# Later statistics and one-by-one units at the batch boundary of a normalised wavelet reconstruction

## The edit

The statistics of the next batch get a table by unit and range: unit 2 and later stand later in the order of VectorE, the extra records are taken in units 3 and 4 in place of unit 0, and their load is issued at unit 2. The first stage of sums moves from unit 3 to unit 5, the second behind the whole of unit 5, its matmul behind the first range of unit 6. For batches 1 to 3, unit 0's channels alone are woven into the last unit, unit 1's into unit 0; ScalarE's order follows. Unit 0 of batches 1 and 2 multiplies its first three ranges in halves of 64 columns, as the later two.

```diff
-SHIFT_AT = 3
+SHIFT_AT = 5
 SUMS_UNIT = UNITS - 2
-STATS = [(0, 1), (2, 3), (4,), (5,), (6,), (7,), (), ()]
+MORE = UNITS
+STATS = {
+    0: [[(0, j), (1, j)] for j in range(5)],
+    1: [[], [], [(2, 0)], [(2, 1), (2, 2)], [(2, 3), (2, 4)]],
+    2: [[(3, 0)], [(3, 1)], [(3, 2), (3, 3)], [(3, 4), (4, 0)], [(4, 1), (4, 2)]],
+    3: [[(4, 3), (4, 4)], [(MORE, 0), (MORE, 1)], [(5, 0), (MORE, 2)], [(5, 1), (5, 2)], [(5, 3), (5, 4)]],
+    4: [[(MORE, 3), (MORE, 4)], [(MORE, 5), (MORE, 6)], [(MORE, 7), (6, 0)], [(6, 1), (6, 2)], [(6, 3), (6, 4)]],
+    5: [[(7, j)] for j in range(5)],
+}
...
         def c_count(b, k, j):
-            return (b * STRIPS + (0 if k < 2 else k)) * RANGES + (2 * j + k if k < 2 else j) + 1
+
+            return (b * STRIPS + (0 if (b, k) < (0, 2) else k)) * RANGES + (2 * j + k if (b, k) < (0, 2) else j) + 1
...
-                if u == 0 and b + 1 < B:
+                if u == 2 and b + 1 < B:
                     load_extra(b + 1)
...
             def in_halves(b, n, j):
 
-                return b + 1 == B or n + 1 == STRIPS or (b, n) == (0, 0) or j >= 3
+                return b + 1 == B or n + 1 == STRIPS or n == 0 or j >= 3
...
-                    if n == SHIFT_AT and b + 1 < B:
+                    following = b + 1 < B
+                    if n == SHIFT_AT and following:
                         shift_sums(b + 1)
-                    if n == SUMS_UNIT and b + 1 < B:
-                        moment_sums(b + 1)
+                    if b and n == 0:
+                        channels(b, 1, 0)
                     for j in range(RANGES):
+                        if n == SUMS_UNIT and j == 1 and following:
+                            moment_sums(b + 1)
+                        if b and n == 0 and j + 1 < RANGES:
+                            channels(b, 1, j + 1)
                         if (b, n) != (0, 0):
                             rows_columns(b, n, j)
-                        if n + 1 == STRIPS and b + 1 < B:
-
+                        if n + 1 == STRIPS and following:
                             if j == 0:
                                 channel_matrix(b + 1)
-                            for r in ((), (0,), (1,), (2,), (3, 4))[j]:
-                                for k in range(2):
-                                    channels(b + 1, k, r)
+                            else:
+                                channels(b + 1, 0, j - 1)
+                    if n + 1 == STRIPS and following:
+                        channels(b + 1, 0, RANGES - 1)
...
                 for j in range(RANGES):
-                    for k in range(1 if b == 0 else 2):
-                        put_range(b, k, j)
+                    put_range(b, 0, j)
                     keep_first(b, j)
-                for k in range(2, STRIPS):
+                for k in range(2 if b == 0 else 1, STRIPS):
                     for j in range(RANGES):
                         put_range(b, k, j)
...
-            def extra_stats(b):
-                dve.wait_ge(extra_loaded, 16 * (b + 1))
-                for n in range(RE):
-                    ins = record(RA + RB + n, x_extra[:, n * 2 * NE:(n + 1) * 2 * NE])
-                ins.then_inc(extra_used, 1)
+            def extra_stats(b, n):
+                if n == 0:
+                    dve.wait_ge(extra_loaded, 16 * (b + 1))
+                ins = record(RA + RB + n, x_extra[:, n * 2 * NE:(n + 1) * 2 * NE])
+                if n + 1 == RE:
+                    ins.then_inc(extra_used, 1)
...
-                    ahead = n == SUMS_UNIT and following
+                    chain = n == SUMS_UNIT and following
                     for j in range(RANGES):
                         add_range(b, n, j)
                         if (b, n) == (0, 0) and j + 2 < RANGES:
                             put_first(j + 2)
-                        if ahead and j == 2:
+                        if chain and j == 1:
                             variance(b + 1)
+                        if chain and j == 3:
                             scale_matrix(b + 1)
                         if following and n == SUMS_UNIT + 1 and j == 0:
                             matrix_out(b + 1)
-                        if following and (b, n) != (0, 0):
-                            for u in STATS[n]:
-
-                                for piece in (range(2 * j, min(2 * j + 2, RANGES)) if u + 1 == UNITS else (j,)):
-                                    unit_stats((b + 1) * UNITS + u, piece)
-                        if following and n + 1 == SUMS_UNIT and j == 2:
-                            sum_moments(b + 1)
                         if following and n == SHIFT_AT and j == 2:
                             pick_shift(b + 1)
+                        if following and n in STATS and (b, n) != (0, 0):
+                            for u, piece in STATS[n][j]:
+                                if u == MORE:
+                                    extra_stats(b + 1, piece)
+                                else:
+                                    unit_stats((b + 1) * UNITS + u, piece)
...
-                    if n == 0 and following:
-                        extra_stats(b + 1)
-                    if n + 2 == SHIFT_AT and following:
+                    if n + 1 == SHIFT_AT and following:
                         sum_shift(b + 1)
+                    if n + 1 == SUMS_UNIT and following:
+                        sum_moments(b + 1)
```

More of the change, by code:

```diff
@@ L234, in unit_of @@
             b, r = divmod(g, STRIPS * RANGES)
-            return (b, r % 2, r // 2) if r < 2 * RANGES else (b, *divmod(r, RANGES))
+            return (b, r % 2, r // 2) if g < 2 * RANGES else (b, *divmod(r, RANGES))
         def hw_count(b, n, j):
@@ L552, in sum_shift @@
                 dve.wait_ge(recorded, b * UNITS + SHIFT_UNITS)
+                dve.wait_ge(extra_used, b + 1)
                 sum_kinds(1, rec[:, 1:2], SHIFT_UNITS).then_inc(shift_shares_ready, 1)
@@ L643, in _ @@
                 if u == 1:
-                    extra_stats(0)
+                    for n in range(RE):
+                        extra_stats(0, n)
                 if u + 1 == SHIFT_UNITS:
@@ L669, in _ @@
                             matrix_out(b + 1)
-                        if following and (b, n) != (0, 0):
-                            for u in STATS[n]:
-                                for piece in (range(2 * j, min(2 * j + 2, RANGES)) if u + 1 == UNITS else (j,)):
-                                    unit_stats((b + 1) * UNITS + u, piece)
-                        if following and n + 1 == SUMS_UNIT and j == 2:
-                            sum_moments(b + 1)
                         if following and n == SHIFT_AT and j == 2:
                             pick_shift(b + 1)
-                    if (b, n) == (0, 0):
-                        for j in range(RANGES):
-                            for u in STATS[0]:
-                                unit_stats(UNITS + u, j)
-                    if n == 0 and following:
-                        extra_stats(b + 1)
-                    if n + 2 == SHIFT_AT and following:
+                        if following and n in STATS and (b, n) != (0, 0):
[4 more added lines that the diff above has]
+                                    unit_stats((b + 1) * UNITS + u, piece)
+                    if (b, n) == (0, 0):
+                        for of_range in STATS[0]:
+                            for u, piece in of_range:
+                                unit_stats(UNITS + u, piece)
+                    if n + 1 == SHIFT_AT and following:
                         sum_shift(b + 1)
+                    if n + 1 == SUMS_UNIT and following:
+                        sum_moments(b + 1)
 def lay_out(x, core):
```

## The computation

```python
def _gn(v, G=32, eps=1e-5):
    B_, H_, W_, C_ = v.shape
    g = v.reshape(B_, H_, W_, G, C_ // G)
    m = jnp.mean(g, axis=(1, 2, 4), keepdims=True)
    s = jnp.var(g, axis=(1, 2, 4), keepdims=True)
    return ((g - m) / jnp.sqrt(s + eps)).reshape(v.shape)

def _L0_conv_ref(x, h):
    h0 = h[::-1]
    sign = jnp.where(jnp.arange(h.shape[0]) % 2 == 0, -1.0, 1.0).astype(h.dtype)
    h1 = sign * h
    out = x
    for axis in range(1, x.ndim):
        s, w = jnp.split(out, 2, axis=axis)
        out = _recon_axis(s, w, h0, h1, axis)   # upsample by 2, correlate with h0 and h1, add
    return out

x = x + _L0_conv_ref(_gn(x), L0_conv_h)
```

## Where the time went without the edit

| | |
|---|---|
| profiled execution, slowest core | 433.5 us, span 432.0 us |
| spans of the eight cores | 421.1 to 432.0 us |
| TensorE matmuls busy | 361.1 us (84%) |
| VectorE busy | 243.8 us (56%) |
| ScalarE busy | 196.0 us (45%) |
| chain that ended last | PE 64%, issue 9%, DMA 8%, ACT 7% |
| moved by DMA | 120.71 MB, mean 279 GB/s |

### One profiled run, no edit

The page is one execution under the profiler, slowest core; times in us unless marked ns, Lnnn a source line. Parts: engine busy times, 40 slices in busy tenths (PEclk is TensorE's granted clock), DMA queues, the critical chain, the costliest instruction groups (busy, mean ns, idle before and its releaser), DMA issues.

```text
span 432.0 us, 14930 instructions; the slowest of 8 cores (421.1 to 432.0 us)
## 1 busy us (share of the span) xinstructions
PE 361.1 (84%) x6200; PEld 346.1 (80%) x6200; DVE 243.8 (56%) x531; ACT 196.0 (45%) x376; POOL 20.4 (5%) x42
## 2 busy tenths in 40 slices
PE   0000887999899989999999988899999988999996
PEld 0000787999788989898899987899999988999995
DVE  2698647896456517695656519695555422333333
ACT  0010065144444595334446694244447684444471
POOL 0000300000000000000000000000000000000000
PEclk9999999899999999999999999999999999999999
DMA  7999999969999989999999989999996665555325
GB/s 202 328 338 333 317 333 330 331 223 323 287 273 298 266 301 255 327 298 344 312 341 324 348 317 275 323 304 366 332 319 226 198 205 208 222 209 198 149 101 196
DMA packets 17058, 120.71 MB, mean 279 GB/s; under 512 B 2400, under 2 KB 2912, under 8 KB 5344
## 3 DMA queue, kind: packets, MB, share of 16 engines
q1 hardware_dynamic: 12528, 87.25, 65.6%
q0 software_dynamic: 4464, 32.51, 19.0%
HBM read 86.20 MB, written 33.55 MB: 277 GB/s over the span
## 4 chain that ended last, share of the span: by engine, by line
PE 64%; issue 9%; DMA 8%; ACT 7%; SPq 7%; DVE 2%; POOL 1%; ACTq 0%; DVEq 0%; POOLq 0%
PE ps_hw L393 46%; PE ps_c L370 17%; ACT z L456 7%; DMA x_ring<-x 4%; DMA masks_sb<-masks 4%; SPq L268 3%; SPq L270 2%; DVE records L503 1%; DVE resid L632 1%; PE ps_stat L334 0%; SPq L275 0%; SPq L276 0%; PE ps_stat L349 0%; POOL taps_sb L308 0%; SPq L261 0%
## 5 line engine op out<-in xcount | busy, mean ns | idle before, releaser
L456 ACT ACTIVATE z<-ps_c 64x448 f32<-64x448 f32 (+1 forms) x310 | 157.1, 507 | 170.4 <-PE ps_c L370 165.7
L393 PE MATMUL ps_hw<-m_hw,z 128*64 128x112 f32 (+1 forms) x3296 | 225.4, 265 | 8.4 <-issue 8.2
L393 PEld LDWEIGHTS ps_hw<-m_hw,z 128*64 128x64 f32 (+1 forms) x3296 | 214.1, 151 | 14.2 <-issue 10.1
L632 DVE TENSOR_TENSOR resid<-ps_hw,resid 128x496 f32<-128x496 f32 (+2 forms) x160 | 98.9, 618 | 143.1 <-PE ps_hw L393 141.7
L370 PE MATMUL ps_c<-mc_full,x_ring 115*64 115x96 f32 x2816 | 134.8, 247 | 15.2 <-issue 7.5
L370 PEld LDWEIGHTS ps_c<-mc_full,x_ring 115*64 115x64 f32 x2816 | 123.9, 137 | 22.7 <-issue 21.1
L503 DVE BATCH_NORM_STATS2 records<-x_ring 128x6 f32<-128x512 f32 (+1 forms) x192 | 114.1, 636 | 23.8 <-DMA x_ring<-x 23.6
L326 POOL DMA_DIRECT2D out<-resid x31 | 16.7, 538 | 355.1 <-DVE resid L636 355.1
L334 PE MATMUL ps_stat<-shares,ones 128*128 128x18 f32 (+1 forms) x16 | 3.4, 293 | 30.8 <-DVE shares L543 30.8
L334 PEld LDWEIGHTS ps_stat<-shares,ones 128*128 128x128 f32 x16 | 2.6, 203 | 31.6 <-issue 30.9
L401 PE MATMUL ps_hw<-ones 128*128 128x128 f32 x64 | 9.5, 318 | 11.0 <-DVE records L503 11.0
(11 more groups left out here) (28 smaller groups left out, 24.2 us busy)
## 6 DMA issues: line engine op xcount, KB each, us to landing
x_ring<-x SPq DMA_DIRECT2D x24, 1408.0 KB, 12.8
resid<-resid_in SPq DMA_DIRECT2D x32, 1024.0 KB, 14.8
out<-resid POOLq DMA_DIRECT2D x31, 1024.0 KB, 10.7
x_extra<-extra SPq DMA_DIRECT2D x4, 1504.0 KB, 20.7
x_ring<-x SPq DMA_DIRECT2D x8, 640.0 KB, 20.2
x_ring<-x SPq DMA_DIRECT2D x6, 768.0 KB, 19.5
x_ring<-x SPq DMA_DIRECT2D x2, 512.0 KB, 21.3
out<-resid SPq DMA_DIRECT2D x1, 608.0 KB, 3.4
```

Of the source, the lines that this page charges most:

```text
L393: mm = nc.tensor.matmul(ps_hw[g % BANKS_HW][at:at + step, i * OWN:i * OWN + N1], z[:, FIRST[j] + i, at:at + step], m_hw[:, (n + 1) % 2, :] ...
L456: ins = nc.scalar.activation(to[:, :, q, :], src[q * 64:q * 64 + 64, 0:n * CO].rearrange("p (n c) -> p n c", c=CO), ACT.Copy)
L632: ins = nc.vector.tensor_tensor(r, src[:, 0:size], r, ALU.add)
```

## Measured

Change in run time: +2.6%.

The changed kernel took 442.32 us (median of 4 runs, 442.13 to 444.57) beside 430.73 us (429.14 to 434.86) of the kernel before: a ratio of 1.026 [1.021, 1.031].

The account below looks back on a forecast made before the run. TensorE was taken to set the pace after the first loads. Boundaries lose 5.4 us, halves gain 1.9, later statistics, load and sums 0: +3.5 us, less 1.5 for swallowed gaps, forecast 434.0 us, range 429.5 to 438.5.

Parts of the forecast that it names:

- the price of such a boundary: Batch boundary, unit 7 to next unit 0: 1.8 us lost at each of three, 5.4 us in all.
- The stand of 3 us at a boundary: Unit 0 after a batch boundary: TensorE's 7.9 us of work against ScalarE's 11.0 us, so TensorE stands 3 us.
- What was taken off it: At the batch boundary: the old order's cost to TensorE, 1.2 us, subtracted from the 3 us stand.
- The halves: Unit 0 of batches 1 and 2, all tiles in halves: 6.13 for 7.10 us, 2 x 0.97 = 1.9 us gained.
- Moving the extra load: Extra load, statistics and sums placed later: removes only VectorE waits already off TensorE's path, counted as 0.
- The discount of 1.5 us: TensorE's stall swallows some issue gaps it pays anyway: 1.5 us taken off the sum.
- The way to the other side: Batches' issue gaps are VectorE's data waits through PSUM; a third of 13.5 us goes, about 427 us; over 1% faster: 0.11.

## Review

### Why the prediction was wrong

The prediction was 434.0 us, about no change (its own sum, 431.6 + 3.5 - 1.5, gives 433.6); the kernel took 442.3 us, 2.6% more than before. The main cause is the one-by-one order: it lengthened each of three batch boundaries (from the end of unit 7's first row range to the end of the next unit 0's last), on the mean of the cores from 21.5 to 25.6 us, 12.1 us together. The step that failed is the price of such a boundary: the prediction had 1.8 us, and the runs show 4.7, of which 2.0 are the clock, for which it had no term. A second cause, the moved extra load, hides behind the order: with the pairwise order put back alone the kernel was still 2.3% slower than before, with the extra load put back alone 2.5%, with both put back 0.2% [-0.2, 0.7].

- **The stand of 3 us at a boundary: right.** The prediction set ScalarE's six copies and five stashes (11 us) against TensorE's work (8 us). TensorE stood 3.0 to 3.1 us for unit 1's first copy at 21 of the 24 boundaries of the eight cores and 2.4 to 2.8 us at the others. With each stash put behind unit 1's copy, the longest wait for a copy was 1.2 us on the slowest core and the ratio to before 1.010, not 1.026.
- **What was taken off it: mis-sized.** The prediction subtracted, at all three boundaries, the 1.2 us that TensorE had waited for copies at the last one of the slowest core, which left 1.8 us. In the mean of eight cores and three boundaries these waits were 0.4 us a boundary before and 3.5 us after. Issue gaps (time in which TensorE waited for nothing that the profile shows) fell from 0.9 to 0.6 us. Together TensorE's idle time at a boundary rose from 1.4 to 4.1 us, by 2.7 us.
- **The clock: the term that was missing.** With the stand TensorE fell to half of its clock (1.2 of 2.4 GHz) for a while: 28 matmuls took 2.85 us, and 1.56 us when spare matmuls filled the stand. In the records the half clock cost 2.0 us a boundary (time at half clock, halved; mean of eight cores and three boundaries). The kernel before lost none there. With the stand filled the granted clock stayed at 1.0, the boundaries were 1.4 to 1.6 us shorter and the ratio was 1.016. The Trainium skill, page "TensorE: Matmul & The Clock Gate", Part 1, has the same two levels and says that the lower one is the default which activity releases; the trace agrees, 0.5 and 1.0 being the only shares granted.
- **The halves: right.** Predicted 0.97 us for each of two units. With the pairwise order put back and unit 0 in halves, the shortest boundary 1 and 2 of any core fell from 21.5 to 20.3 us, while boundary 3, in halves before too, stayed within 0.2 us (20.5 and 20.3 us). Thus 3 x (2.7 + 2.0) - 1.9 = 12.2 us, against the 12.1 measured.
- **Moving the extra load, counted at 0 with the statistics and sums: wrong.** The prediction read where VectorE waited, not what filled the DMA engines. Before, the extra load ran at the boundary, when no buffer of x was free. Moved two units on, it left that time nearly empty (12 GB/s in one slice of 2.75 us on core 4) and came among loads that fill the engines. In the changed kernel this showed little, a wait of 1.0 us a core for the sums, because TensorE lost its time at the boundary first. With the pairwise order put back TensorE was early. Then unit 7's x came later than the sums of the next batch wanted, TensorE waited 5.1 us a core for the sums and again lost clock, and the rest of batches 1 and 2 (between the boundaries) took 77 us in place of 71. With the load back too that wait was 0.3 us and the rest 73 us.
- **The discount of 1.5 us, for issue gaps that the stall would swallow: right in kind.** TensorE's issue gaps fell from 8.8 to 5.7 us a core, 1.0 us of that at the three boundaries, where the 2.7 us above has it already. With the stand shortened, by the stash behind the copies, they were 10.7 us. Outside the boundaries the mean core gained 2.7 us, most of it (2.2 us) in the first batch; which part of the change brought that was not tried.
- **The way to the other side, data waits of VectorE that reach TensorE as issue gaps: not seen.** VectorE's wait for x on the slowest core fell by 4.4 us while the span grew by 8.7 us.

So the batch has two limits of nearly the same length. A batch, counted as one boundary and the rest ahead of it, takes 96 to 98 us in the changed kernel; 98 us with the pairwise order and the extra load moved; and without either 92 to 93 (before) or 94 to 95 us (both put back). That is why undoing the order alone gained nothing. With the load alone put back the order still held the boundaries at 24.6 to 25.5 us, and the issue gaps rose to 12.0 us a core.

Open: why the one-by-one order in the kernel before is slower (4.1%) than the whole change, and why the gain of the halves does not show when order and load are both put back. There the issue gaps, 13.5 us a core against 8.8 in the profile of the kernel before, would cover it; whether they come with the edit or with the chip of that run is not shown.

### What to carry to other kernels

When two engines hand work over in a chain, a copy that is not yet needed (here the stash) belongs behind the one that the next engine waits for; and a stand of TensorE is to be priced with the slower matmuls that may follow it, here 2 us on top of 3. The extra load cost little while nothing else could be loaded: before moving such a load, look at the DMA row for what fills the hole it leaves. If undoing a part brings nothing, undo two: a second limit may lie right under the first.

### What was not expected of the hardware

In the changed kernel TensorE's stand at a boundary, 3.0 to 3.1 us at 21 of 24 (eight cores, three boundaries) and 2.4 to 2.8 us at three, mostly with gaps of 0.3 to 1.9 us shortly ahead of it, came with the half clock at 23 of them, and spare matmuls in that time prevented it at all 24. Length alone does not decide: the one boundary that kept its clock had a stand of 3.1 us like the others.

The issue gaps have a companion in the trace. The DMA queue that brings instructions moved 51 packets of 16 KB on the slowest core of the changed kernel (packets, MB, share of the engines' time):

```profile
q8 instruction: 51, 0.84, 0.8%
```

Such a packet comes every 7.2 us (median). Of TensorE's issue gaps longer than 0.3 us, from 62 us on, all 537 in the eight profiles of eight cores ended 0.7 to 1.6 us after one had been moved. Five of six packets brought no such gap. So the gaps read as waits of TensorE for its own instructions, which travel through the same DMA engines as the data; what makes them longer in one kernel than in another was not tried.
